# Attention and relation softmax on 28 partitions by 128 columns, in chunks of seven blocks

## The chip, the cores and the metric

The kernel runs on one core of one Trainium2 chip, with five engines: TensorE (matmuls; PE), VectorE (DVE), ScalarE (ACT), GpSimd (POOL) and SyncE (SP), which here only issues DMAs. The metric is the device time of one execution in microseconds, the median of several runs.

## What is computed

Four graph layers on 100000 nodes with 64 features and 50000 edges, sorted by destination. Each layer adds to x and normalizes. The change touches the second and the third, whose core is a softmax over the edges that end in one node:

```python
# layer 1 (attention)
z = feature @ W_out + b_out
e = gelu(s_src[src] + s_dst[dst])          # s_src = z @ attn_w[:64], s_dst = z @ attn_w[64:]
m = segment_max(e, dst); ex = exp(e - m[dst])
a = ex / max(segment_sum(ex, dst)[dst], 1e-20)
h = segment_sum(a[:, None] * z[src], dst) + (feature @ res_W + res_b)

# layer 2 (relations), proj[n, r] = nfeat[n] @ relation_weight[r]
att = sum(proj[src, etype] * tanh(proj[dst, etype] + efeat), axis=-1)
ex = exp(att - segment_max(att, dst)[dst]); a = ex / segment_sum(ex, dst)[dst]
h_nb = segment_sum(nfeat[src] * a[:, None], dst)
out = leaky_relu((nfeat + h_nb) @ fc.T) + leaky_relu((nfeat * h_nb) @ fc2.T)

x = layernorm(x + layer(x))                # after every layer
```

## The kernel before

The edges stand in slots: 98 blocks (`BLOCKS`) of 512 (`EDGE_BLOCK`), each of four tiles of 128 (`TILES`, `P`). Slots of one node follow each other, so a sum over a node's edges is a running sum along the slots that a flag resets.

The kernel is a row of stages, each an `nc.Block` with one instruction stream per engine. `over_turns` writes each stream: it takes (step, lag, blocks) and in turn T runs step n = T - lag of each, in the order in which they are listed. An engine works through its stream in order; semaphores tie the streams together. A lag is thus how many turns after its first load a block is dealt with, and the order inside a turn is that of the list.

**Attention stage** (`attention_phase`). GpSimd gathers the source rows of a block (four indirect DMAs). On TensorE a turn has `turn` (four transposes of rows into `t_rows_t`), `add_up` (lag X + 2: per tile two matmuls of 64 columns, with the tile of `scan` as the stationary operand), and `match` (the score of the destination: one matmul, the weights a column of scores in an otherwise empty 14 wide window `score_cols`, so that each block's scores land in its own partition of `score_t`, 14 x 512). On VectorE: `sum_up` (the running sum, which reads the turned rows), `match_source` and `keep_score` (the source's score), `weigh` (the gathered rows times their shares), and the normalization `powers`, `invert`, `mask`, `scale`. A block comes twice: first for its score, and X = CHUNK + 11 = 25 turns later weighed by its shares. There are thus 98 + 25 turns of running sums: a filling, a middle with both halves, and a tail with the second alone.

**Relation stage** (`relation_phase`), from the last block to the first. `sum_up` reads turned rows from PSUM and writes the running sum into `r_both_t`; ScalarE copies it (`copy`, r_scan); TensorE's `join` puts the gathered rows beside it; VectorE's `mask` makes five masked copies; TensorE's `project` multiplies them. The score is `match`: a matmul with a window of `ones_cols`, into `score_t`, 7 x 512. X = CH + 8 = 15 with CH = 7.

**Softmax** (class `Softmax`) works on chunks of CHUNK = 14 blocks in attention and CH = 7 in relations. A block is a partition, its 512 slots the columns. ScalarE's `keep` copies the scores out of PSUM (through Gelu in attention). VectorE raises the running maximum within rows (`raise_rows`), the row ends are turned by TensorE (`turn_ends`), a short scan runs over them (`run_peaks`), is turned back (`turn_peaks`), and the maximum is run again with its true start (`raise_all`). `soften` takes the differences, ScalarE's `weigh` the exponentials, and the sum goes the same way (`sum_rows`, `turn_sums`, `run_totals`, `turn_totals`, `sum_all`). `share_out` divides. `turn_shares` turns the shares so that an edge is a partition, four transposes. In attention VectorE's `weigh` reads them in PSUM (`share_t`); in relations `keep_shares` copies them to `own_share` first. `soft.after(lag, step, engine)` puts a step that many turns after the last block of a chunk.

## Time and profile before

| | |
|---|---|
| median of 3 runs | 5080.18 us (5079.29 to 5082.51) |
| the profiled execution: own time | 5083.74 us |
| its span, first to last instruction | 5081.9 us |
| busy over the span | PE 85%, DVE 66%, POOL 56%, ACT 37% |
| mean granted TensorE clock | 0.886 |

The profile lists, for each instruction, when it ran and what its engine waited for before it. PE is the matmul side of TensorE, PEld its loads of the stationary operand. [...] An fp32 matmul stands as two passes, a transpose as one. Stretches are given from the start of the span.

### The profile page before, as it was taken

What the parts mean: (1) busy time and instruction counts of PE and PEld (TensorE: products, weight loads), DVE (VectorE), ACT (ScalarE), POOL (GpSimd) and SP (SyncE); (2) the same over time, 40 slices, a digit from 0 to 9 for tenths busy, and PEclk for the clock granted to TensorE, in tenths of its full rate; (3) what the DMA queues carried; (4) which work ended last, traced back from release to release, by engine and by line L of the source; (5) the groups of instructions that cost most, each with busy time, mean ns of one, the idle gap of its engine ahead of it and who ended that gap; (6) DMA issues with size and microseconds to landing.
All of it is one profiled execution on the core that took longest, in us unless ns stands there. A gap on an engine that the chain in (4) does not pass through costs nothing. (4 is left out here: it accounts for less than half of the span.)

```text
span 5081.9 us, 79008 instructions
## 1 busy us (share of the span) xinstructions
PE 4321.3 (85%) x24557; PEld 2936.6 (58%) x24557; DVE 3370.7 (66%) x6947; ACT 1894.7 (37%) x3531; POOL 2834.3 (56%) x2859
## 2 busy tenths in 40 slices
PE   5989998999989997588887889899898677777666
PEld 1268887788867776166675455555555444444444
DVE  9967777667768887567765788888887633333332
ACT  0056666444445444011211245455454322222222
POOL 0066664776756665776613544444442167777777
PEclk9989999999989999666656989899899689988998
DMA  1079997899866675444423434344342132222221
GB/s 38 1 237 287 288 287 237 217 231 237 230 176 186 189 192 147 92 114 112 116 62 84 98 89 101 92 96 94 93 96 68 47 67 66 65 64 55 65 66 29
DMA packets 1124517, 649.04 MB, mean 128 GB/s; under 512 B 907542, under 2 KB 940589, under 8 KB 1124104
## 3 DMA queue, kind: packets, MB, share of 16 engines
q1 hardware_dynamic: 1036296, 555.84, 39.9%
q0 software_dynamic: 87808, 88.16, 8.8%
q8 instruction: 203, 3.33, 0.3%
q14 instruction: 210, 1.72, 0.1%
HBM read 384.69 MB, written 261.63 MB: 127 GB/s over the span
## 5 line engine op out<-in xcount | busy, mean ns | idle before, releaser
L2215 POOL DMA_INDIRECT r_got<-x_table,slot_idx x392 | 435.6, 1111 | 743.9 <-DVE r_both_t L2439 312.5
L1084 POOL DMA_INDIRECT o_rows<-in_x_dram,dst_idx x392 | 370.2, 944 | 468.6 <-POOLq L347 265.8
L2530 POOL DMA_INDIRECT m_rows<-x_table,slot_idx x392 | 376.1, 960 | 235.9 <-issue 118.8
L2669 DVE TENSOR_TENSOR_SCAN m_both<-m_keep,m_both,m_rows_t 128x512 f32<-128x512 bf16 x97 | 124.2, 1280 | 564.9 <-PE m_rows_t L2592 564.9
L1994 POOL DMA_INDIRECT t_got<-x_table,slot_idx x392 | 384.5, 981 | 188.7 <-issue 109.4
L1535 POOL DMA_INDIRECT b_rows<-h_table,slot_idx x392 | 369.6, 943 | 207.6 <-issue 91.5
L1346 POOL DMA_INDIRECT a_got<-node_table,src_idx x392 | 375.5, 958 | 194.8 <-DVE a_conv L1482 56.9
L2538 POOL DMA_INDIRECT out_dram<-s_res,put_out x392 | 390.6, 996 | 137.3 <-issue 111.7
L2314 PE MATMUL r_source_t<-r_masked,rel_pair 64*128 64x512 f32 x980 | 467.1, 622 | 0.0
L2316 PE MATMUL r_own_t<-r_masked,rel_pair 64*128 64x512 f32 x980 | 467.0, 622 | 0.0
L1238 ACT ACTIVATE s_square<-s_sum_t 128x256 f32<-128x256 f32 x392 | 149.4, 381 | 786.6 <-PE s_sum_t L2068 385.5
L2369 ACT ACTIVATE r_scan<-r_both_t 128x512 f32<-128x512 f32 (+1 forms) x113 | 67.3, 596 | 670.0 <-DVE r_both_t L2439 670.0
L2448 DVE SCALAR_TENSOR_TENSOR r_masked<-r_half,r_both_t 128x512 f32<-128x512 bf16 x490 | 300.9, 678 | 11.6 <-issue 6.0
L1040 DVE TENSOR_REDUCE n_power<-n_square 128x8 f32<-128x512 f32 x294 | 198.1, 674 | 166.2 <-ACT n_square L993 163.8
L2314 PEld LDWEIGHTS r_source_t<-r_masked,rel_pair 64*128 64x128 f32 x980 | 184.8, 197 | 211.0 <-issue 179.8
L1244 DVE TENSOR_REDUCE s_power<-s_square 128x4 f32<-128x256 f32 x392 | 162.7, 415 | 205.1 <-ACT s_square L1238 203.1
L2592 PE MATMUL m_rows_t<-ident,m_rows 128*128 128x128 f32 x392 | 76.1, 328 | 247.9 <-issue 247.9
L2439 DVE TENSOR_TENSOR_SCAN r_both_t<-r_keep,r_scan,r_rows_t 128x512 f32<-128x512 f32 (+1 forms) x112 | 143.9, 1284 | 158.5 <-PE r_rows_t L2292 158.2
L2639 ACT ACTIVATE m_hidden_t<-m_hidden_t,m_b 128x512 f32<-128x512 f32 x98 | 64.9, 662 | 474.5 <-PE m_hidden_t L2601 474.5
L891 PE MATMUL n_turned_t<-ident,n_rows 128*128 128x128 f32 x1176 | 185.8, 281 | 43.1 <-DMA n_rows<-x_table 29.5
L2068 PE MATMUL s_sum_t<-res_pair,t_scan 128*128 128x64 f32 x784 | 211.3, 365 | 0.0
L2592 PEld LDWEIGHTS m_rows_t<-ident,m_rows 128*128 128x128 f32 x392 | 51.0, 165 | 271.3 <-issue 271.1
(402 smaller groups left out, 12370.7 us busy)
## 6 DMA issues: line engine op xcount, KB each, us to landing
x_table<-n_res SPq DMA_DIRECT2D x196, 256.0 KB
n_rows<-x_table SPq DMA_DIRECT2D x196, 256.0 KB
x_table<-s_res SPq DMA_DIRECT2D x294, 128.0 KB
node_table<-n_wide SPq DMA_DIRECT2D x98, 272.0 KB, 4.0
h_table<-n_conv SPq DMA_DIRECT2D x98, 256.0 KB
x_table<-s_res SPq DMA_DIRECT2D x98, 256.0 KB
r_feats<-in_edge_attr_dram SPq DMA_DIRECT2D x390, 64.0 KB
n_rows<-in_x_dram SPq DMA_DIRECT2D x97, 256.0 KB
```

Of the source, the lines that this page charges most:

```text
L1040: nc.vector.tensor_reduce(self.power[:, n % 2], self.square[:, n % 2], AX_X, ALU.add).then_inc(self.powered[n], 1)
L1084: nc.gpsimd.indirect_dma_start(out=rows[:, n % 4, t, :], out_offset=None, in_=x, in_offset=bass.IndirectOffsetOnAxis(ap=dst_idx[:, n * TIL ...
L1346: nc.gpsimd.indirect_dma_start(out=got[:, n % 4, t, :], out_offset=None, in_=node_table, in_offset=bass.IndirectOffsetOnAxis(ap=src_idx[:, ...
L1535: nc.gpsimd.indirect_dma_start(out=rows[:, n % 4, t, 0:D], out_offset=None, in_=h_table, in_offset=bass.IndirectOffsetOnAxis(ap=slot_idx[: ...
L1994: nc.gpsimd.indirect_dma_start(out=got[:, n % RING, t, :], out_offset=None, in_=x1_table, in_offset=bass.IndirectOffsetOnAxis(ap=slot_idx[ ...
L2068: last = nc.tensor.matmul(to[:, t, :], scan[:, b % SCANS, k], res_pair[:, 1, :], start=False, stop=True, skip_group_check=True)
L2215: nc.gpsimd.indirect_dma_start(out=got[:, n % RING, t, :], out_offset=None, in_=x2_table, in_offset=bass.IndirectOffsetOnAxis(ap=slot_idx[ ...
L2314: nc.tensor.matmul(source_t[:, :], rel_pair[0:D, k, :], masked[0:D, n % 2, k, :], start=(k == 0), stop=(k == PAIRS - 1), skip_group_check= ...
L2316: last = nc.tensor.matmul(own_t[:, :], rel_pair[D:P, k, :], masked[D:P, n % 2, k, :], start=False, stop=(k == PAIRS - 1), skip_group_check ...
L2448: nc.vector.scalar_tensor_tensor(out=masked[:, n % 2, k, :], in0=half[:, n % 3, :], scalar=float(k), in1=both_t[:, :], op0=ALU.is_equal, o ...
L2530: nc.gpsimd.indirect_dma_start(out=rows[:, n % 4, t, 0:D], out_offset=None, in_=x3_table, in_offset=bass.IndirectOffsetOnAxis(ap=slot_idx[ ...
L2538: nc.gpsimd.indirect_dma_start(out=out, out_offset=bass.IndirectOffsetOnAxis(ap=put_out[:, n * TILES + t:n * TILES + t + 1], axis=0), in_= ...
```

## The change

Both stages now use chunks of seven blocks, and a row of the softmax is one tile of 128 edges: 7 x 4 = 28 partitions by 128 columns. In attention this makes fourteen chunks of seven; in relations the number of chunks stays fourteen.

The score is made by edge: the block's tile is the stationary operand and the score weights one moving column, so a tile's 128 scores land in one column of `score_t` (128 x 28). ScalarE keeps that (`kept_score`), and a new step `turn_scores` on TensorE turns it to 28 x 128 in PSUM, where VectorE reads it. In attention the source's scores are no longer added by four matmuls but by VectorE (`add_scores`), and there are two banks for `score_t`. The shares are turned by one transpose, and attention too copies them to `own_share` (`keep_shares`). X in attention is CHUNK + 10 = 17; several lags move by one. The lows of rows (`row_low`) come by tile.

```diff
-CHUNK = 14
+CHUNK = 7
@@ class Softmax
-            self.score_t = pb(c, "f_score_t", [chunk, EDGE_BLOCK])
+            self.score_t = [pb(c, f"f_score_t{h}", [P, rows]) for h in range(score_banks)]
-            self.score = sb(c, "f_score", [chunk, EDGE_BLOCK])
+            self.score = self.small_t[0:rows, 384:384 + P]
+            self.kept_score = sb(c, "f_kept_score", [P, 2, rows])
-            self.peak = sb(c, "f_peak", [chunk, EDGE_BLOCK + 1])
+            self.peak = sb(c, "f_peak", [rows, P + 1])
...
+        def turn_scores(self, pe, c):
+            pe.wait_ge(self.kept[c], self.kept.done(c))
             if c >= 1:
+                pe.wait_ge(self.shares_kept[c - 1], self.shares_kept.done(c - 1))
+            nc.tensor.transpose(self.score, self.kept_score[:, c % 2, :], ident[:, :]).then_inc(self.scores_turned[c], 1)
...
-            for t in range(TILES):
-                to = self.share_t[c % 2][:, t, :] if self.share_t else self.small_t[:, 128 + t * self.chunk:128 + (t + 1) * self.chunk]
-                last = nc.tensor.transpose(to, self.share[:, t * P:(t + 1) * P], ident[0:self.chunk, 0:self.chunk])
-            last.then_inc(self.shares_turned[c], 1)
+            nc.tensor.transpose(self.small_t[:, 320:320 + self.rows], self.share[:, :], ident[0:self.rows, 0:self.rows]).then_inc(self.shares_turned[c], 1)
@@ attention_phase
-        X = CHUNK + 11
+        X = CHUNK + 10
@@ attention, match
-                        if n % CHUNK == 0:
-                            if n // CHUNK - 1 >= 0:
-                                pe.wait_ge(soft.kept[n // CHUNK - 1], soft.kept.done(n // CHUNK - 1))
-                        nc.tensor.matmul(soft.score_t[:, :], soft.slide(score_cols, n), scan[:, n % SCANS, :],
-                                         start=(n % CHUNK == 0), stop=False, skip_group_check=True)
+                        if n // CHUNK >= 2:
+                            pe.wait_ge(score_added[n // CHUNK - 2], score_added.done(n // CHUNK - 2))
+                        for t in range(TILES):
+                            last = nc.tensor.matmul(soft.score_at(n, t), scan[:, n % SCANS, t * P:(t + 1) * P], score_col[:, :],
+                                                    start=True, stop=True, skip_group_check=True)
@@ attention, SyncE
-                    over_turns((load, 0, BLOCKS), (load_soft, 0, BLOCKS), soft.after(11, soft.store_betas, sp), (load_betas, X, BLOCKS),
+                    over_turns((load, 0, BLOCKS), (load_soft, 4, BLOCKS), soft.after(10, soft.store_betas, sp), (load_betas, X, BLOCKS),
@@ attention, VectorE
+                        nc.vector.tensor_tensor(whole_score[:, k % 2, :], soft.scores_of(k),
+                                                source_score[:, k % 2].rearrange("p j t -> p (j t)"), ALU.add).then_inc(score_added[k], 1)
-                    over_turns((invert, X + 3, BLOCKS), (weigh, X, BLOCKS), (sum_up, 1, BLOCKS + X), (match_source, 1, BLOCKS), (mask, X + 3, BLOCKS),
+                    over_turns(soft.after(10, keep_shares, dve), (invert, X + 3, BLOCKS), (weigh, X, BLOCKS), (sum_up, 1, BLOCKS + X), (match_source, 1, BLOCKS), (mask, X + 3, BLOCKS),
@@ relation, match
-                        last = nc.tensor.matmul(soft.score_t[:, :], soft.slide(ones_cols, n), pair[:, n % 2, :],
-                                                start=(n % CH == 0), stop=(n % CH == CH - 1), skip_group_check=True)
+                        for t in range(TILES):
+                            last = nc.tensor.matmul(soft.score_at(n, t), pair[:, n % 2, t * P:(t + 1) * P], ones[:, 0:1],
+                                                    start=True, stop=True, skip_group_check=True)
```

How the instructions stand, first TensorE in the middle of the attention stage, before, a turn with its score matmul (names: `t_rows_t` the turned rows, `s_sum_t` the sums of `add_up`, output partitions x columns at the end):

```order
L2047 MATMUL f_score_t<-t_scan,score_cols 14x512
L2039 MATMUL t_rows_t_4<-ident,t_rows 128x128 x4
L2063 MATMUL s_sum_t_4<-out_wide,ones_0 128x256
L2066 MATMUL s_sum_t_4<-w_out_cen,t_scan 128x64
L2068 MATMUL s_sum_t_4<-res_pair,t_scan 128x64
L2066 MATMUL s_sum_t_4<-w_out_cen,t_scan 128x64
```

and after, at the turns in which a chunk's scores and row ends are turned:

```order
L2053 MATMUL f_score_t_4<-score_col,t_scan 128x1 x4
L1792 MATMUL f_small_t<-ident,f_kept_score 28x128
L2045 MATMUL t_rows_t_4<-ident,t_rows 128x128 x4
L2064 MATMUL s_sum_t_4<-out_wide,ones_0 128x256
L2067 MATMUL s_sum_t_4<-w_out_cen,t_scan 128x64
L2069 MATMUL s_sum_t_4<-res_pair,t_scan 128x64
```

The one matmul of 512 columns has become four of one column; the rest of the turn stays.

VectorE in the attention stage, before, from the last operation of `share_out` on (in brackets the semaphores waited for; `f_tensor` is TensorE's, `f_vector` VectorE's own):

```order
L1922 TENSOR_TENSOR f_share<-f_share,f_weight 14x512 [waits f_vector]
L1926 TENSOR_SCALAR f_beta<-f_share 14x512 [waits f_beta_out_0,f_vector]
L1928 TENSOR_TENSOR f_beta<-f_beta,f_same 14x512 [waits f_vector]
L1265 RECIPROCAL s_scale<-s_deviation 128x4 [waits s_ready,s_rooted]
L2104 TENSOR_TENSOR t_rows<-t_got,f_share_t_4 128x4x64 [waits turned,gathered_3,f_tensor]
```

and after:

```order
L1930 TENSOR_TENSOR f_share<-f_share,f_weight 28x128 [waits f_vector]
L1934 TENSOR_SCALAR f_beta<-f_share 28x128 [waits f_beta_out_0,f_vector]
L1936 TENSOR_TENSOR f_beta<-f_beta,f_same 28x128 [waits f_vector]
L1953 COPY f_own_share<-f_small_t 128x28 [waits weighed,f_tensor]
L1262 RECIPROCAL s_scale<-s_deviation 128x4 [waits s_ready,s_rooted]
L2105 TENSOR_TENSOR t_rows<-t_got,f_own_share 128x4x64 [waits turned,gathered_1,f_vector]
L2123 SCALAR_TENSOR_TENSOR t_scan<-t_keep,t_scan,t_rows_t_4 128x512 [waits s_summed,same_in_1,scanned,beta_in_0,turned]
```

The copy of the shares, with its wait for TensorE, has come in at the head of the turn, ahead of the normalization, the weighing and the running sum (shown as SCALAR_TENSOR_TENSOR).

VectorE in the relation stage, where a chunk's shares are made, before:

```order
L1909 SCALAR_TENSOR_TENSOR f_total<-f_decay,f_small,f_weight 7x512 [waits f_tensor,f_vector]
L1914 TENSOR_SCALAR f_total<-f_total 7x512 [waits f_vector]
L1920 RECIPROCAL f_share<-f_total 7x512 [waits f_vector,f_tensor]
L1922 TENSOR_TENSOR f_share<-f_share,f_weight 7x512 [waits f_vector]
L1926 TENSOR_SCALAR f_beta<-f_share 7x512 [waits f_beta_out_1,f_vector]
L1928 TENSOR_TENSOR f_beta<-f_beta,f_same 7x512 [waits f_vector]
L2439 SCALAR_TENSOR_TENSOR r_both_t<-r_keep,r_scan,r_rows_t 128x512 [waits masks_made,same_in_3,copied,beta_in_0,turned]
```

and after:

```order
L1917 SCALAR_TENSOR_TENSOR f_total<-f_decay,f_small,f_weight 28x128 [waits f_tensor,f_vector]
L1922 TENSOR_SCALAR f_total<-f_total 28x128 [waits f_vector]
L1928 RECIPROCAL f_share<-f_total 28x128 [waits f_vector,f_tensor]
L1930 TENSOR_TENSOR f_share<-f_share,f_weight 28x128 [waits f_vector]
L1934 TENSOR_SCALAR f_beta<-f_share 28x128 [waits f_beta_out_1,f_vector]
L1936 TENSOR_TENSOR f_beta<-f_beta,f_same 28x128 [waits f_vector]
L2450 SCALAR_TENSOR_TENSOR r_both_t<-r_keep,r_scan,r_rows_t 128x512 [waits masks_made,same_in_3,copied,beta_in_0,turned]
```

Here only the sizes change; the next running sum stands behind them as before.

## Rows read from the trace of the kernel before

**Rows 1.** The page's first line.

```profile
span 5081.9 us, 79008 instructions
```

**Rows 2.** Stretches: length, busy us (count) of PE, PEld, DVE, ACT, POOL; PEclk, DMA.

```profile
2039.63:2104.08 64.45, 37.79 (x104) 12.25 (x104) 34.15 (x49) 1.96 (x2) 47.51 (x50) 0.70 0.45 103
2039.63:2700.11 660.48, 549.32 (x2475) 387.35 (x2475) 443.10 (x946) 111.99 (x246) 369.42 (x376) 0.63 0.41 97
2256.46:2338.41 81.95, 74.03 (x347) 51.81 (x347) 58.49 (x134) 16.59 (x36) 55.21 (x57) 0.65 0.48 114
2647.90:2682.90 35.00, 35.00 (x170) 34.50 (x169) 20.90 (x50) 5.45 (x16) 0.00 (x0) 0.50 0.24 62
3244.11:3332.83 88.72, 80.12 (x407) 46.99 (x406) 73.32 (x127) 44.40 (x67) 40.76 (x36) 0.90 0.40 95
2725.80:4021.70 1295.90, 1136.21 (x5672) 659.00 (x5672) 1032.74 (x1770) 585.24 (x909) 550.38 (x479) 0.90 0.38 89
```

**Rows 3.** Stretches, the same columns: five turns of the relation stage.

```profile
3254.57:3267.72 13.15, 12.52 (x64) 6.09 (x62) 12.95 (x24) 6.06 (x9) 6.41 (x6) 1.00 0.45 108
3267.72:3281.40 13.68, 11.62 (x53) 8.40 (x54) 9.44 (x17) 8.71 (x13) 5.36 (x5) 0.75 0.34 72
3281.40:3297.05 15.65, 12.65 (x66) 6.14 (x64) 15.28 (x25) 4.79 (x8) 6.69 (x5) 1.00 0.42 101
3297.05:3311.90 14.85, 12.80 (x57) 9.10 (x58) 9.94 (x18) 6.18 (x9) 5.37 (x5) 0.66 0.26 58
...
3322.36:3332.83 10.47, 10.17 (x57) 5.75 (x56) 8.23 (x15) 6.54 (x10) 5.90 (x6) 1.00 0.48 115
```

**Rows 4.** Timeline of the relation stage: start, us, engine, line, operation [idle before].

```profile
3269.78 0.91 PE L2299 MATMUL r_both_t<-ident,r_got 128*64 128x128 f32 x4 [2.39 <-ACT r_scan L2369]
...
3275.73 1.18 PE L2314 MATMUL r_source_t<-r_masked,rel_pair 64*128 64x512 f32 x1
...
3322.36 1.29 DVE L2439 TENSOR_TENSOR_SCAN r_both_t<-r_keep,r_scan,r_rows_t 128x512 f32<-128x512 f32 x1 [2.10 <-PE r_rows_t L2292]
...
3323.11 1.02 PE L2325 MATMUL f_score_t<-r_pair,ones_cols 128*7 128x512 f32 x2
...
3323.68 0.60 ACT L2369 ACTIVATE r_scan<-r_both_t 128x512 f32<-128x512 f32 x1 [4.29 <-DVE r_both_t L2439]
...
3324.44 0.60 PE L2299 MATMUL r_both_t<-ident,r_got 128*64 128x128 f32 x4 [0.30 <-ACT r_scan L2369]
...
3327.64 0.69 PE L2314 MATMUL r_source_t<-r_masked,rel_pair 64*128 64x512 f32 x1
```

**Rows 5.** Relation stage by line, VectorE: form, count | busy us, mean ns | idle before.

```profile
L1920 DVE RECIPROCAL f_share<-f_total 7x512 f32<-7x512 f32 x14 | 46.8, 3340 | 0.5
...
L1278 DVE TENSOR_TENSOR s_res<-s_sum_t,s_masked 128x256 f32<-128x256 f32 x95 | 40.3, 424 | 3.2
...
L1829 DVE TENSOR_TENSOR_SCAN f_peak<-f_low,f_peak,f_score 7x512 f32<-7x512 f32 x14 | 17.8, 1272 | 0.5
...
L1836 DVE TENSOR_TENSOR f_below<-f_score,f_peak 7x512 f32<-7x512 f32 x14 | 9.5, 679 | 0.5
...
L1815 DVE TENSOR_TENSOR_SCAN f_peaks<-f_row_low_row,f_peaks,f_small_t 1x7 f32<-1x7 f32 x13 | 2.7, 206 | 0.0
```

**Rows 6.** TensorE, 1.2 GHz: timeline row, and lines with min/median/max ns, first/last start.

```profile
2381.20 1.88 PE L2047 MATMUL f_score_t<-t_scan,score_cols 128*14 128x512 f32 x2
...
L731 PE MATMUL few_t<-ones,carried x4: 300/300/320, 22.4 to 22.9; 1*98 1x1 f32 x4
...
L2066 PE MATMUL s_sum_t<-w_out_cen,t_scan x8: 315/421/422, 2384.3 to 2386.9; 128*128 128x64 f32 x8
...
L1941 PE MATMUL f_share_t<-ident,f_share x4: 261/261/281, 2146.3 to 2146.6; 14*128 14x14 f32 x4
```

**Rows 7.** By line, VectorE: the clearing of the scan buffers of both stages.

```profile
L2095 DVE MEMSET t_scan<- 64x14848 f32 x1 | 12.4, 12432 | 3.0 <-issue 3.0
...
L2411 DVE MEMSET r_scan<- 64x10752 f32 x1 | 9.0, 9018 | 2.3 <-issue 2.3
```

205 lines of the change are left out of this document (103 added, 102 removed).

## Prediction

> **What bounds the kernel now.** The profiled execution spans 5081.9 us [rows 1]. The change touches two of its stages, so I read those, turn by turn: the granted clock and busy times of stretches first, then one turn in order of time, then the durations of the forms that change.
>
> The relation stage takes 1295.9 us from its first running sum to its last [rows 2]. Of seven turns, three take 10.47 us (one of them stands in the rows) and four take 13.15, 13.68, 15.65 and 14.85 us [rows 3]; the seven together take 88.72 us [rows 2]. These four are the turns in which a chunk's softmax passes through VectorE (lags 6 to 9). A turn without softmax is a loop through three engines [rows 4]: VectorE's running sum at 3322.36, ScalarE's copy at 3323.68, TensorE's join at 3324.44, then sums and projections until the next rows are turned. VectorE is busy 8.23 us of 10.47 there [rows 3], so it has 2.2 us to spare. In the turn of 15.65 us it is busy 15.28 us: the softmax has used up the spare time, and TensorE waits. There is a second cost. After such waits the granted clock falls: it is 0.75 and 0.66 in the turns of 13.68 and 14.85 us, 1.00 in the others [rows 3]. From join to first projection takes 3.20 us at 2.4 GHz, and 5.95 us after a wait of 2.39 us, when TensorE runs at 1.2 GHz [rows 4].
>
> The attention stage is different. Fourteen turns take 81.95 us, 5.85 us each, at a mean clock of 0.65, and TensorE is busy 74.03 us of it [rows 2]. TensorE is the limit, and its clock decides. In the tail, where only turning and adding up are left (eight turns, 35.00 us), it is busy all of the time and yet granted 0.50 throughout [rows 2]. So being busy is not what brings the clock to 2.4 GHz here: both operations are many short passes, each behind a weight load of its own. What the tail lacks against the stretch before is the score matmul of 512 columns.
>
> **The softmax operations.** On 7 or on 14 partitions by 512 columns an operation costs by its columns: the scan 1.27 us, a two-operand operation 0.68, the reciprocal 3.34 [rows 5]. The scan of 7 columns takes 0.21 us [rows 5], so 128 columns should take 0.21 + 121 x (1.27 - 0.21)/505 = 0.46 us. By the same way of a fixed part and a part by columns I take 0.28 us for two operands (0.42 at 256 columns) and 0.95 for the reciprocal. A chunk has four scans, five two-operand operations, two of one operand (0.2 each now) and a reciprocal: 5.1 + 3.4 + 0.8 + 3.3 = 12.6 us before, 1.8 + 1.4 + 0.4 + 0.95 = 4.6 us after.
>
> **Relation stage.** The chunk stays at seven blocks, so only the sizes and the score matmul change. Lag 6 keeps one scan, three two-operand operations and three small ones: 1.7 us, inside the spare 2.2. Lag 7 waits for ScalarE's exponentials and then needs 0.5 us: the cover just holds. Lag 8 has 2.5 us; it sticks out 0.3 us, and nothing at all if TensorE is late itself. On TensorE the small turns of lags 5 to 9 stand in the loop: about 10 passes and their waits, 1.7 us in a chunk. With the waits gone the clock should stay at 2.4 GHz in most turns; I leave 1.5 us a chunk for the turns in which it does not. So a chunk costs 7 x 10.47 + 0.3 + 1.7 + 1.5 = 76.7 us in place of 88.72: 12.0 us less, for the eleven chunks that run whole beside the projections, and I take 10 us for each of the three at the ends, whose turns are shorter: 132 + 30 = 162 us less. The excess that stays may be 1 to 6 us a chunk: 130 to 195 us less.
>
> The score matmul in this stage stands between the write and the join. Before, it is two passes from 3323.11 to 3324.13, and TensorE then waits 0.30 us for the copy [rows 4]. After, it is eight passes with a 128-wide weight load and one column. The running sum and the copy hide it either way: nothing gained in a plain turn, and nothing lost up to 0.3 us.
>
> **Attention stage, the score matmul.** Now it is on the path. Before: two passes, 1.88 us at 1.2 GHz [rows 6]. After: eight passes. The trace has a pass of this kind at 1.2 GHz, 98 weights wide and one column: four that start from 22.4 to 22.9 us, 0.17 apart, which for 128 wide is 0.22 [rows 6]. The sums (128 wide, 64 columns) stand in pairs with those of the next line; the eight of one line start from 2384.3 to 2386.9, with six of the other line between them, 13 steps of 0.20 [rows 6]. So eight passes are 1.6 to 1.8 us, as long as before. The lower bound is the turn of the shares, 128 wide and 14 columns: four from 2146.3 to 2146.6, 0.10 apart [rows 6], which would make 0.9 us with the last one's end. It is a transpose, so I take the 98-wide row.
>
> [...]
>
> **Attention stage, the clock.** With the 512 columns gone from every turn, each turn looks like the tail: short passes behind loads. I expect 0.50 all through. A turn is then 4.38 (a tail turn, 35.00/8) + 2.0 for the score matmul with its waits = 6.4 us, against 5.85 now: what is lost are the short turns at 2.4 GHz. A chunk adds 1.6 us of small passes on TensorE (seven stages, about 0.23 each with its wait). It also adds a new wait: the copy of the shares is now the first thing that VectorE does at lag 10, and waits for TensorE's last operation of that turn. Behind it on VectorE stand the weighing (0.42), the running sum (1.29) and the scaling (0.42 twice, with 0.4 of small ones) that TensorE's next turn needs: 3.1 us less the 0.9 in which TensorE turns rows, 2.2 us a chunk. So 7 x 6.4 + 1.6 + 2.2 = 48.6, 6.95 us a turn.
>
> **Attention stage, the count.** X falls from 25 to 17. Before: 122 steps from first to last running sum, 660.5 us [rows 2]. After: 16 of filling, which the gathers pace (GpSimd busy 47.5 us of 64.45 [rows 2]) and which I leave at 64.5; 81 full turns at 6.95, 563; 17 of tail at 4.38 and 5 us for the last chunks' softmax, 79.5. Sum 707, 46.5 us more. The clearing of the scan buffer before the first load goes from 14848 to 10752 columns, 12.4 to 9.0 us [rows 7]: 3.4 less. The seven more column loads ahead of it on SyncE (0.4 us each) end before the clearing does, and would show only if it were under 6 us. The match no longer waits at a chunk's start for ScalarE; that wait is in the 5.85, not in the 6.4, so it isn't counted twice. Together +43 us; from +15 (fewer waits) to +70.
>
> Preparation changes by some small DMAs and one memset less: nothing.
>
> **Sum.** -162 + 43 = -119 us. The profiled execution's own time is 5083.7 us (1.8 around its span of 5081.9), which gives 4964.7; the median of the runs lies 3.6 us below it, so I say **4961**. By the bounds of both stages its own range is 4900 to 5010.
>
> **Rivals.**
> - *The stalls go only half* (0.20). ScalarE's table loads delay the exponentials, or the shorter operations still leave TensorE a wait long enough to lose the clock once in each chunk: 2.75 us for the loss [rows 4] and some 3 us of waits stay. Then a chunk gives 6 us: 14 x 6 = 84, and the time is 5040. For it: even turns at full clock have only 2.2 us to spare.
> - *The weight load is short* (0.07), as for the transposes: 0.85 us less in each of 81 turns, 69 us: 4892. Against it: two rows of fp32 loads.
> - *Attention runs at 2.4 GHz* (0.06). Then VectorE sets the turn (58.49 us in 14 turns, 4.2 us [rows 2], with waits 4.5): 81 x 2.45 = 198 us less and some 15 in the tail: 4750. [...]
> - *Slower: the relation stage loses the clock in its plain turns* (0.09). The score matmul gave 1.02 us of full columns just ahead of the light part of the turn (join and sums). Without them the clock could fall there in every turn, at 2.75 us each: 98 x 2.75 = 270, and the time is 5231. It is slower than before from 43 such turns on (119/2.75). Against it: one write of 512 columns stays in each turn, and the projections stand from 3327.64 to near the turn's end [rows 4].
> - *The change doesn't do what it says* (0.03): if the operations on 28 partitions, now reading scores from PSUM, were no shorter, twice as many chunks in attention would cost 7 x 12.6 = 88 us more and nothing would go in the relation stage: 5210.
>
> **Numbers.** The forecast has 0.55. The range leaves out the case at 2.4 GHz, the slower one and the last (0.18 together) and reaches to the others: 4890 to 5050. A measurement of this kernel tells about 0.2%, 10 us, from no change. Faster by more: 0.55 + 0.20 + 0.07 + 0.06 less a little for a mixture, 0.87; slower 0.10; within 0.03.
>
> **What would show it.** Right: seven relation turns of 75 to 79 us with a clock near 1.00; scans of 28x128 near 0.46 us; attention turns of 6.4 us at 0.50, PE busy nearly all of the time, and the score matmul's eight passes in 1.7 us; the last running sum of attention some 45 us later after the first than the 660.5 of now. Wrong: a relation clock below 0.9, score passes 0.11 us apart, or attention at 1.00.

## The result, and the profile after

The changed kernel takes 5016.86 us (5016.41 to 5019.73, 3 runs) against 5080.18: ratio 0.9876, 95% interval 0.9854 to 0.9898. It is faster by 63 us. The forecast was 4961, 119 us faster; its range of 4890 to 5050 holds the time. The direction was right and the gain about half of what was forecast.

The first line of the page of after [rows 1]:

```profile
span 5015.1 us, 81559 instructions
```

Stretches of it. The columns are as in [rows 2]: from and to, length, busy us and count of PE, PEld, DVE, ACT and POOL, then PEclk (the clock granted to TensorE, as a share of its full clock), the DMA share and GB/s.

```profile
2032.61:2713.73 681.12, 632.03 (x3045) 610.27 (x3045) 419.95 (x1113) 146.24 (x301) 361.90 (x379) 0.50 0.40 94
2138.74:2600.65 461.91, 443.87 (x2150) 432.39 (x2150) 285.40 (x792) 108.18 (x221) 273.52 (x287) 0.50 0.43 102
2184.89:2277.19 92.30, 88.76 (x430) 86.47 (x430) 57.06 (x160) 21.64 (x45) 53.39 (x56) 0.50 0.42 102
2683.39:2709.62 26.23, 26.23 (x128) 25.86 (x127) 15.67 (x37) 4.09 (x12) 0.00 (x0) 0.50 0.27 61
...
2739.43:3954.28 1214.85, 1113.08 (x6232) 735.42 (x6232) 933.33 (x1770) 568.69 (x909) 545.22 (x479) 0.90 0.40 95
2739.43:2927.96 188.53, 159.19 (x756) 96.11 (x757) 100.90 (x157) 26.08 (x47) 92.47 (x92) 0.81 0.41 93
2980.80:3790.26 809.46, 762.29 (x4461) 507.95 (x4460) 665.16 (x1270) 431.32 (x670) 407.63 (x350) 0.94 0.44 104
```

The first two rows are the attention stage and its 70 middle turns, then fourteen turns and six turns of the tail. The last three are the relation stage, its first eighteen turns, and seventy turns (ten chunks) in its middle. The same stretches of before that [rows 2] do not hold:

```profile
2137.34:2548.14 410.80, 361.00 (x1654) 247.69 (x1654) 288.41 (x646) 81.40 (x173) 286.97 (x292) 0.65 0.48 112
...
2725.80:2900.43 174.63, 142.66 (x667) 70.80 (x668) 109.49 (x157) 27.51 (x47) 96.03 (x92) 0.92 0.43 100
2957.01:3844.36 887.35, 801.14 (x4061) 470.10 (x4060) 733.17 (x1271) 443.95 (x670) 409.90 (x350) 0.90 0.40 95
```

So the span fell by 66.8 us like this (the medians differ by 63.3, since the profiled execution of before was 3.6 above its median):

| | before | after | change | forecast |
|---|---|---|---|---|
| attention, first to last running sum | 660.5 | 681.1 | +20.6 | +46.5 |
| relations, first eighteen turns | 174.6 | 188.5 | +13.9 | |
| relations, ten chunks in the middle | 887.4 | 809.5 | -77.9 | |
| relations, the rest | 233.9 | 216.9 | -17.0 | |
| relations, all | 1295.9 | 1214.9 | -81.0 | -162 |
| start of attention | 2039.6 | 2032.6 | -7.0 | -3.4 |

After the relation stage nothing moved by more than 0.6 us. Of the earlier start, the smaller clearing explains 3.4 (9.0 us in place of 12.4, [rows 7]); the rest is of the size by which this moment differs between runs: among the kernels below that are equal up to there (all but that with chunks of fourteen) it lies between 2033.9 and 2039.8.

The traces record the granted clock as a share alone. The texts on record write 2.4 GHz for a share of 1.00 and 1.2 GHz for one of 0.50, and are to be read so: from join to first projection [rows 4] the share is 1.00 in the 3.20 us and 0.51 in the 5.95. What the two shares are worth can be estimated from starts in before, where a bf16 matmul of 512 columns is followed by the next after 0.22 us at 1.00 and after 0.43 us at 0.50, some 2.4 and 1.2 columns in a nanosecond:

```profile
4206.15 0.38 PE L2608 MATMUL m_new_t<-m_count,split 128*128 128x512 bf16 x1
4206.37 1.02 PE L2609 MATMUL m_new_t<-m_both,u_w_low 128*128 128x512 f32 x2
```
```profile
4078.46 0.59 PE L2608 MATMUL m_new_t<-m_count,split 128*128 128x512 bf16 x1
4078.89 0.59 PE L2609 MATMUL m_new_t<-m_both,u_w_low 128*128 128x512 f32 x1
```

Four turns of the relation stage of after that answer to [rows 3], from one chunk:

```profile
3415.43:3426.96 11.53, 11.07 (x68) 7.17 (x67) 11.33 (x24) 6.06 (x9) 6.29 (x6) 1.00 0.42 103
3426.96:3440.69 13.73, 12.82 (x62) 8.57 (x61) 9.94 (x17) 7.95 (x13) 5.90 (x5) 0.75 0.36 87
3440.69:3452.68 11.99, 11.53 (x73) 7.42 (x71) 11.62 (x26) 4.79 (x8) 5.90 (x5) 1.00 0.44 104
3452.68:3463.50 10.82, 9.51 (x61) 6.45 (x61) 8.34 (x17) 6.06 (x9) 5.60 (x5) 1.00 0.45 98
```

The turn of 15.65 us with VectorE busy 15.28 is gone: the longest busy time here is 11.62 (12.83 over the ten chunks). In this chunk one fall of the clock is left of two. Not every chunk is like it: in the ten chunks of before 20 turns have a clock of 0.75 or less, two in each; in those of after 16 turns have a clock of 0.86 or less, one to three in each, and a chunk takes 79.5 to 84.2 us.

TensorE and VectorE in attention, by time (start, us, engine, line, operation, idle before), where the shares of a chunk are copied:

```profile
2228.41 1.81 PE L2053 MATMUL f_score_t<-score_col,t_scan 128*128 128x1 f32 x8
2230.15 0.30 PE L1947 MATMUL f_small_t<-ident,f_share 28*128 28x28 f32 x1
2231.23 1.09 PE L2045 MATMUL t_rows_t<-ident,t_rows 128*128 128x128 f32 x4 [0.77 <-issue]
2233.31 0.37 PE L2064 MATMUL s_sum_t<-out_wide,ones 128*128 128x256 bf16 x1 [0.99 <-DVE s_res L1275]
...
2230.49 0.19 DVE L1953 COPY f_own_share<-f_small_t 128x28 f32<-128x28 f32 x1 [3.65 <-PE f_small_t L1947]
2230.70 0.43 DVE L2105 TENSOR_TENSOR t_rows<-t_got,f_own_share 128x256 f32<-128x256 f32 x1
2231.04 1.27 DVE L2123 TENSOR_TENSOR_SCAN t_scan<-t_keep,t_scan,t_rows_t 128x512 f32<-128x512 f32 x1
```

The eight passes of the score take 1.81 us at a granted clock of 0.50, where the old two took 1.88 [rows 6]. VectorE waits 3.65 us for the turned shares, and behind that TensorE is idle for 0.77 and 0.99 us.

### The profile page after: what moved, and what is told of

Read it like the earlier page. It is cut to its first block and busy times, and to the rows that moved or that the text cites. A ratio compares the mean times of both kernels' runs of the same rounds, so it can differ in the third digit from the quotient of the medians.

```text
span 5015.1 us, 81559 instructions
## 1 busy us (share of the span) xinstructions
PE 4373.6 (87%) x25475; PEld 3236.8 (65%) x25687; DVE 3245.4 (65%) x7112; ACT 1912.4 (38%) x3586; POOL 2820.4 (56%) x2859
## 5 line engine op out<-in xcount | busy, mean ns | idle before, releaser
L2000 POOL DMA_INDIRECT t_got<-x_table,slot_idx x392 | 374.4, 955 | 247.9 <-DVE t_scan L2123 100.2
L2326 PE MATMUL r_source_t<-r_masked,rel_pair 64*128 64x512 f32 x980 | 484.4, 641 | 0.0
L2328 PE MATMUL r_own_t<-r_masked,rel_pair 64*128 64x512 f32 x980 | 484.3, 641 | 0.0
L2069 PE MATMUL s_sum_t<-res_pair,t_scan 128*128 128x64 f32 x784 | 248.7, 421 | 0.0
L2067 PE MATMUL s_sum_t<-w_out_cen,t_scan 128*128 128x64 f32 x784 | 238.2, 408 | 0.0
```

The costliest lines, as they stand in the source:

```text
L2000: nc.gpsimd.indirect_dma_start(out=got[:, n % RING, t, :], out_offset=None, in_=x1_table, in_offset=bass.IndirectOffsetOnAxis(ap=slot_idx[ ...
L2067: nc.tensor.matmul(to[:, t, :], scan[:, n % SCANS, k], w_out_cen[:, :], start=False, stop=False, skip_group_check=True)
L2069: last = nc.tensor.matmul(to[:, t, :], scan[:, b % SCANS, k], res_pair[:, 1, :], start=False, stop=True, skip_group_check=True)
L2326: nc.tensor.matmul(source_t[:, :], rel_pair[0:D, k, :], masked[0:D, n % 2, k, :], start=(k == 0), stop=(k == PAIRS - 1), skip_group_check= ...
L2328: last = nc.tensor.matmul(own_t[:, :], rel_pair[D:P, k, :], masked[D:P, n % 2, k, :], start=False, stop=(k == PAIRS - 1), skip_group_check ...
```

## Experiments

Of each edit the lines that matter are shown; the buffers that take the unused outputs are left out.

### The relation stage: columns beside the score

```diff
@@ relation, match
+                        nc.tensor.matmul(soft.score_t[0][0:7, 64:512], ones[:, 0:7], pair[:, n % 2, 0:448],
+                                         start=True, stop=True, skip_group_check=True)
                         for t in range(TILES):
```

> The changed kernel, and in the relation stage one more fp32 matmul of 448 columns ahead of each block's score matmul, its output unused (as many full columns as the old score matmul had, within 12%). Theory 1: the relation stage lost its clock for want of those columns. Then the filling turns go from 10.4 to about 8.9 us and the clock there from a mean of 0.8 to 1.00, and most of the turns of 14.1 us in the chunks fall to about 12; against that up to 0.4 us a turn, where the matmul sticks out of the 0.46 us that TensorE waits before the join. Relation stage 1180 to 1200 us in place of 1214.9, time about 4990. Theory 2: the clock falls because TensorE waits for VectorE in the softmax turns and for the transfers in the filling, whatever stands in the score's place. Then nothing comes back, the plain turns cost up to 0.4 us more, and the time is 5020 to 5055.

Measured: 5020.03 us, 0.9873 (0.9855 to 0.9891): no change against 5016.86. Its first eighteen turns, one filling turn, and the ten chunks:

```profile
2741.76:2914.24 172.48, 150.31 (x786) 82.86 (x787) 101.01 (x157) 26.19 (x47) 93.03 (x93) 0.94 0.44 102
2818.30:2827.32 9.02, 8.34 (x46) 4.59 (x46) 5.07 (x7) 1.19 (x2) 4.81 (x6) 1.00 0.46 104
...
2963.75:3796.02 832.27, 824.24 (x4601) 501.60 (x4600) 661.86 (x1270) 431.43 (x670) 405.86 (x350) 0.95 0.42 101
```

The same filling turn of before took 8.94 us at 1.00, that of after 10.29 at 0.83:

```profile
2790.62:2799.56 8.94, 7.83 (x38) 3.69 (x38) 5.07 (x7) 1.19 (x2) 5.08 (x6) 1.00 0.46 106
```
```profile
2810.60:2820.89 10.29, 8.97 (x46) 5.66 (x45) 5.07 (x7) 1.19 (x2) 5.10 (x5) 0.83 0.42 92
```

In the filling theory 1 holds: with the columns back the clock is back, and 188.5 us become 172.5. In the chunks the matmul costs more than the clock gives: 832.3 against 809.5. The score and it are longer than the wait they stand in (the plain turns take 10.9 to 11.4 us in place of 10.46), and turns of 13 us with a fall of the clock are new: 18 turns of the ten chunks have one, against 16. Together the two effects nearly cancel: the stage takes 1223.1 us in place of 1214.9.

### The relation stage: the same columns where TensorE waits

```diff
@@ relation, join
+                        if (n < 17 and n % CH not in (2, 3)) or n % CH in (5, 6, 0, 1):
+                            nc.tensor.matmul(soft.score_t[0][0:7, 64:512], ones[:, 0:7],
+                                             rel_pair[:, 0:4, :].rearrange("p k d -> p (k d)")[:, 0:448],
+                                             start=True, stop=True, skip_group_check=True)
                         pe.wait_ge(gathered[n], gathered.done(n))
                         pe.wait_ge(copied[n], copied.done(n))
```

> The changed kernel, and in the relation stage one fp32 matmul of 448 columns, its output unused, just ahead of the join, where TensorE waits, in twelve of the seventeen filling turns and in four of every seven turns after them (those in which the softmax holds up VectorE). Theory 1: the clock falls in these turns because TensorE has too few columns there, and the wait has room for them. Then the filling gives back 12 to 16 us and the turns of 14.1 us become 12, some 30 us: stage 1170 us in place of 1214.9, time 4970 to 4975. Theory 2: the clock falls by the wait itself. Then only the filling gains, or nothing: 5000 to 5017.

Measured: 4982.24 us, 0.9799 (0.9781 to 0.9817), 34.6 less than after. The stage is 1181.28 us. Its ten chunks, one of the seven among them that have no fall of the clock, and the turns that answer to the second and third of the four above:

```profile
2975.01:3763.76 788.75, 763.46 (x4541) 489.29 (x4540) 660.23 (x1270) 431.13 (x670) 394.81 (x350) 0.98 0.44 106
3372.35:3450.29 77.94, 75.07 (x455) 48.09 (x454) 66.18 (x127) 43.12 (x67) 39.17 (x35) 1.00 0.45 109
3415.67:3427.50 11.83, 11.77 (x73) 7.49 (x71) 9.85 (x18) 7.94 (x13) 5.90 (x5) 1.00 0.43 112
3427.50:3439.47 11.97, 10.99 (x68) 6.61 (x67) 11.60 (x26) 4.79 (x8) 5.90 (x5) 1.00 0.40 94
```

In the first of these turns, the added matmul (start, us) and the join behind it, which waits for nothing:

```profile
3416.75 0.92 PE L2309 MATMUL f_score_t<-rel_pair,ones 128*7 128x448 f32 x2
3417.72 0.60 PE L2315 MATMUL r_both_t<-ident,r_got 128*64 128x128 f32 x4
```

In the turn of 13.73 us the clock now stays at 1.00 and it takes 11.83. The stage lies between the two theories, nearer to the first: the chunks gave 20.7 us of the 30, the first eighteen turns 9 of 12 to 16. In the ten chunks 4 turns have a fall of the clock, where after had 16. The seven chunks without one take 77.4 to 78.0 us each, of which 0.35 is a filler in a turn that is plain otherwise (10.81 for 10.46). That is still 4.2 to 4.7 above seven turns of 10.46 us, so something else is left in them (see the last section).

### Attention: the 512 columns beside the new score

```diff
@@ attention, match
+                        nc.tensor.matmul(full_t[0:14, :], ident[:, 0:14], scan[:, n % SCANS, :],
+                                         start=True, stop=True, skip_group_check=True)
                         for t in range(TILES):
```

> The changed kernel, and in the attention stage one more fp32 matmul of 512 columns on the block's running sums ahead of each score, its output unused: the old score matmul beside the new one. Theory 1: the 512 columns were what brought the clock back to 2.4 GHz in the old kernel. Then the mean clock of the stage is 0.65 to 0.9 and not 0.50, and a full turn takes 5.5 to 7 us though it has more work: stage 600 to 730 us against 681, time 4935 to 5065. Theory 2: the clock is held down by the waits or by the weight loads. Then it stays at 0.50, the turn grows by the matmul's 1.9 us, and the time is about 5017 + 98 x 1.9 = 5200.

Measured: 5181.78 us, 1.0198 (1.0181 to 1.0215). The 70 middle turns:

```profile
2150.94:2753.32 602.38, 584.34 (x2290) 446.58 (x2290) 285.94 (x792) 108.12 (x220) 266.28 (x280) 0.50 0.32 78
```

Theory 1 falls: the clock stays at 0.50 (0.52 over the whole stage, with the filling), and the stage grows by 163 us; the time is 18 us under the 5200 of theory 2. That the 512 columns were missing is not enough of a reason.

### Attention: the old form of the score beside the new softmax

```diff
@@ attention, match
-                        for t in range(TILES):
-                            last = nc.tensor.matmul(soft.score_at(n, t), scan[:, n % SCANS, t * P:(t + 1) * P], score_col[:, :],
-                                                    start=True, stop=True, skip_group_check=True)
+                        nc.tensor.matmul(full_t[0:14, :], ident[:, 0:14], scan[:, n % SCANS, :],
+                                         start=True, stop=True, skip_group_check=True)
                         if n % CHUNK == CHUNK - 1:
+                            last = nc.tensor.matmul(soft.scores_of(n // CHUNK), ident[:, :], ones[:, 0:soft.rows],
+                                                    start=True, stop=True, skip_group_check=True)
```

> The changed kernel with the score of the attention stage in its old form alone: one fp32 matmul of 512 columns on each block's running sums. The four one-column matmuls are left out (the softmax works on a constant in their place, written once a chunk), so the time is that of the old form of the score beside the new softmax. Theory 1: what the stage lost is the clock, and the new form took it, since its eight loads and passes fill 1.8 us with hardly a column. Then the mean clock is 0.6 to 0.7 again, the stage takes 620 to 650 us in place of 681, and the time is 4955 to 4985. Theory 2: the small passes and waits of twice as many chunks took the clock. Then it stays near 0.50 and the time is 5010 to 5025.

This kernel leaves out the scores, so it gives a time and no usable output. Measured: 4910.05 us, 0.9657 (0.9638 to 0.9675), 106.8 less than after and below the range of theory 1. The middle turns:

```profile
2139.88:2502.69 362.81, 330.68 (x1750) 231.07 (x1750) 279.13 (x791) 107.48 (x221) 275.93 (x286) 0.76 0.54 129
```

Here the clock is at 0.76, higher than the 0.65 of before. Together with the run before it this says: the clock is lost because the eight loads and passes of the new score stand in every turn, not because twice as many chunks do, and it is not given back by putting 512 columns next to them. A turn is 5.18 us, against 5.87 in before and 6.60 in after. So in attention the rest of the change (the softmax above all, and the source's scores on VectorE) is worth 0.7 us a turn, and the new form of the score costs 1.4. What it is in these passes (their loads, their number, their single column) no run separates.

### Attention: the copy of the shares

```diff
@@ attention, VectorE
-                    over_turns(soft.after(10, keep_shares, dve), (invert, X + 3, BLOCKS), (weigh, X, BLOCKS), (sum_up, 1, BLOCKS + X),
+                    over_turns((invert, X + 3, BLOCKS), (weigh, X, BLOCKS), (sum_up, 1, BLOCKS + X),
...
-                               soft.after(9, soft.sum_all, dve), soft.after(9, soft.share_out, dve))
+                               soft.after(9, soft.sum_all, dve), soft.after(9, soft.share_out, dve), soft.after(10, keep_shares, dve))
```

> The changed kernel with the copy of the shares moved in VectorE's order of the attention stage: from the head of its turn, where it waits for TensorE's last operation of that turn, to the end of the same turn. Theory 1, the step of the prediction: that wait holds up the weighing and the running sum and costs 2.2 us a chunk; then 14 chunks give back some 30 us, 4987. Theory 2: TensorE is the limit at 1.2 GHz and makes up the wait in the next turns; then nothing, 5012 to 5020.

Measured: 4994.86 us, 0.983 (0.9814 to 0.9846), 22.0 less than after. The copy by line (form, count, busy us, mean ns, idle before), in after and then here, and last the middle turns here:

```profile
L1953 DVE COPY f_own_share<-f_small_t 128x28 f32<-128x28 f32 x14 | 2.6, 185 | 43.5 <-PE f_small_t L1947 43.5
```
```profile
L1953 DVE COPY f_own_share<-f_small_t 128x28 f32<-128x28 f32 x14 | 2.6, 186 | 5.5 <-PE f_small_t L1947 5.5
```
```profile
2137.40:2579.24 441.84, 441.84 (x2152) 433.92 (x2151) 285.10 (x791) 108.11 (x220) 276.49 (x290) 0.50 0.44 107
```

VectorE waited 3.1 us for it in each chunk, now 0.4. Ten chunks are 20.1 us shorter, 2.0 each, for the 2.2 forecast, and the stage 23.7 in place of some 30. Theory 1 holds in its mechanism; the time is 8 us above its 4987. TensorE is now busy in all of the 441.84 us, at 0.50.

### Attention: chunks of fourteen

```diff
-CHUNK = 7
+CHUNK = 14
```

> The changed kernel with chunks of fourteen blocks in attention again (56 partitions by 128 columns, X = 24; the relation stage keeps seven). Theory 1, the prediction's count: a chunk costs 3.8 us of its own and a turn at the ends less than a full one. Seven chunks less give 27 us, seven turns more at the ends cost 14 us, the larger clearing 3.4 us: 5005 to 5010. Theory 2: a chunk costs nothing of its own on the path; then 17 us more, 5034.

Measured: 5024.09 us, 0.9886 (0.9869 to 0.9903), between the two theories. The stage takes 683.22 us. Seven turns of the filling, four turns without any work on a chunk, and a whole chunk of fourteen turns:

```profile
2057.28:2092.62 35.34, 19.75 (x84) 16.94 (x84) 14.97 (x21) 0.00 (x0) 26.64 (x29) 0.50 0.32 78
...
2326.48:2350.80 24.32, 24.32 (x118) 24.07 (x118) 13.60 (x33) 2.73 (x8) 17.32 (x19) 0.50 0.48 112
2311.85:2401.11 89.26, 87.49 (x418) 85.68 (x418) 52.14 (x136) 15.63 (x36) 53.26 (x56) 0.50 0.44 105
```

A turn without a chunk's work is 6.08 us, so a chunk adds 89.26 - 14 x 6.08 = 4.1 us here, and 46.15 - 7 x 6.08 = 3.6 in after (92.30 us are two of its chunks). The price of a chunk was about right (3.8), and half as many chunks save 14 x 3.6 - 7 x 4.1 = 21.7 us, for 27 expected. The seven more turns at each end in place of full ones cost 7 x (5.05 + 4.37 - 6.08) = 23.4 us, for 14 expected. What the count had wrong is above all the filling: its turns take 5.05 us, not the 4.0 that the prediction spread over all of them. Together that is 1.7 us more; the stage grew by 2.1.

### Attention: what lifts the clock and what holds it

The first of these two has two fillers a turn and, once a chunk, two matmuls of 512 columns; the second has only the latter. Both have the late copy.

```diff
@@ attention, TensorE
+                    def filler(n, of=192, times=1):
+                        for _ in range(times):
+                            nc.tensor.matmul(full_t[0:14, 0:of], ident[:, 0:14],
+                                             rel_pair[:, 0:4, :].rearrange("p k d -> p (k d)")[:, 0:of],
+                                             start=True, stop=True, skip_group_check=True)
+                    def burst(eng, k):
+                        filler(0, 512, 2)
...
-                    over_turns((turn, 1, BLOCKS + X), (add_up, X + 2, BLOCKS), (match, 2, BLOCKS),
+                    over_turns((turn, 1, BLOCKS + X), (filler, 1, BLOCKS + X), (add_up, X + 2, BLOCKS), (match, 2, BLOCKS), (filler, 2, BLOCKS),
...
-                               soft.after(10, turn_shares, pe))
+                               soft.after(10, turn_shares, pe), soft.after(10, burst, pe))
```

> The kernel with the late copy of the shares, and in the attention stage fillers on TensorE whose output is unused: a fp32 matmul of 192 columns behind the turn of the rows and another behind the score, and once a chunk, behind the turn of the shares, two of 512 columns. Theory 1: at 2.4 GHz a turn of this stage is short enough that its columns and the fillers' hold the clock, and it is only the rise that needs dense work. Then the mean clock is 0.8 or more, a turn is about 5 us, the stage takes 540 to 600 us in place of 657, and the time is 4880 to 4940. Theory 2: the waits of the softmax turns bring the clock down whatever stands beside them. Then it is back at 0.50 soon after each dense piece, the fillers cost some 1.3 us a turn, and the time is 5080 to 5130.

> The kernel with the late copy of the shares and once a chunk, behind the turn of the shares, two fp32 matmuls of 512 columns, but without the two fillers of 192 columns in each turn. Theory 1: dense work lifts the clock, but the turns of the new kernel have too few columns to hold it at 2.4 GHz. Then the clock rises behind the dense piece and falls within the next turn or two: mean clock 0.55 to 0.7, stage 630 to 670 us, time 4970 to 5010. Theory 2: once up, the clock stays up until a wait; the fillers did nothing. Then it is as with them: a stage of 550 to 590 us, time 4890 to 4930.

Measured: 4900.14 us, 0.9641 (0.9624 to 0.9657) with the fillers, and 4889.32, 0.9625 (0.961 to 0.964) with the dense piece alone; both against 4994.86 with the late copy. The middle turns of the first, then of the second with three pieces of them:

```profile
2137.74:2510.04 372.30, 368.90 (x2490) 281.31 (x2489) 278.46 (x791) 108.92 (x222) 279.89 (x282) 0.87 0.52 126
```
```profile
2137.57:2495.05 357.48, 344.67 (x2192) 306.87 (x2191) 278.18 (x791) 108.05 (x220) 272.14 (x281) 0.73 0.55 131
...
2218.50:2231.50 13.00, 12.56 (x115) 12.19 (x114) 12.20 (x39) 3.75 (x9) 9.97 (x10) 1.00 0.69 180
2232.50:2251.50 19.00, 19.00 (x89) 17.20 (x89) 13.21 (x37) 6.06 (x11) 14.43 (x16) 0.50 0.38 86
2252.80:2272.50 19.70, 17.89 (x163) 17.25 (x163) 17.46 (x49) 6.41 (x15) 15.00 (x16) 1.00 0.69 168
```

TensorE in the second, at the border of the last two pieces:

```profile
2249.63 3.21 PE L2076 MATMUL t_full_t<-rel_pair,ident 128*14 128x512 f32 x4
2252.78 0.66 PE L2046 MATMUL t_rows_t<-ident,t_rows 128*128 128x128 f32 x4
```

The clock rises right behind the dense piece (the turn of rows takes 0.66 us at 2252.78, 1.09 in after) and stays up for three to five turns, then falls and waits for the next piece. So theory 1 of the second run is right about the clock (0.70 over the stage) and wrong about the time (4889 for at least 4970): I had counted on one or two turns. Theory 1 of the first run came out in clock, stage (562.87 us) and time. The fillers do hold the clock (0.87), but a turn at a granted clock of 1.00 has no room for them: the stage takes 562.87 us with them and 552.15 without, so they cost more than the clock brings.

### Both stages together

Each has the late copy and the relation stage's fillers. The first has the two fillers and two dense matmuls in attention; the second adds 384 columns in each of two waiting turns and a third dense matmul; the third has 96 columns a turn, 256 in the waiting turns and two dense matmuls; the fourth has no fillers and two dense matmuls at lags 7 and 10.

> The fillers of both stages together: those of the run with the held clock in attention and the late copy of the shares (it took 4900.1) and those ahead of the join in the relation stage (34.7 us less than the changed kernel). If the two stages are independent, 4900.1 - 34.7 = 4865.5, between 4858 and 4873. If the gain of one depends on how the other stands, less: over 4880.

> As the run before, with one 384-column filler more in each of the two turns of a chunk in which TensorE waits for the sums and totals of the attention softmax, and three in place of two matmuls of 512 columns behind the turn of the shares. Theory 1: the clock of attention is lost in the softmax turns for want of columns, and three stretches of 24 to 51 us at 1.2 GHz follow since two matmuls did not always suffice for the rise. Then hardly a stretch is lost, the mean clock is 0.95 or more, and the time is 4835 to 4860. Theory 2: these losses come from the waits alone; then the clock is as before, the added work costs 2 us a chunk, and the time is 4870 to 4895.

> The late copy of the shares, the fillers of the relation stage, and in attention a filler of 96 columns a turn behind the score (in place of two of 192), 256 columns in each of the two turns of a chunk that wait for the sums and totals, and two of 512 behind the turn of the shares. Theory 1: at 2.4 GHz a turn has almost the columns that hold the clock, so a small filler does it, and without the 0.8 us of the larger ones a turn falls from 5.0 to about 4.3 us: mean clock 0.9 or more, attention stage 500 to 525 us, time 4805 to 4830. Theory 2: the small filler holds nothing; the clock falls after each dense piece as without it: stage 545 to 560 us, time 4845 to 4870.

> The late copy of the shares, the fillers of the relation stage, and in attention two fp32 matmuls of 512 columns twice a chunk (at lags 7 and 10) and no filler in the plain turns. Theory 1: a dense piece brings 14 to 20 us at 2.4 GHz and costs 2 to 3.5 us; a second one in the chunk fills most of what was left at 1.2 GHz (17 us a chunk). Then the mean clock is 0.85 or more, the stage takes 515 to 540 us in place of 552, and the time is 4820 to 4843. Theory 2: the second piece falls where the clock is still up or the softmax waits bring it down at once; then it only costs, and the time is 4855 to 4890.

| | us | ratio to before, 95% |
|---|---|---|
| fillers, both stages | 4866.39 | 0.9571 (0.9556 to 0.9587) |
| more of them | 4851.61 | 0.956 (0.9544 to 0.9575) |
| small fillers | 4856.72 | 0.9564 (0.9551 to 0.9577) |
| two dense pieces | 4844.88 | 0.9539 (0.9526 to 0.9552) |

The attention stage in the second and in the fourth:

```profile
2035.31:2583.88 548.57, 540.04 (x3611) 387.08 (x3612) 411.85 (x1112) 145.93 (x301) 370.29 (x379) 0.91 0.49 117
```
```profile
2035.16:2585.14 549.98, 509.15 (x3160) 426.18 (x3160) 409.92 (x1113) 146.17 (x301) 367.21 (x379) 0.75 0.48 117
```

The sum of the two stages' gains (4865.5) came out to a microsecond. With more fillers the time is in the range of theory 1, the clock is under it (0.91 over the stage, 0.97 over its middle, for 0.95 or more). The small fillers missed theirs (4805 to 4830): the clock is 0.76 over the stage, and they gained nothing over the dense piece alone (4889.3 - 34.6 = 4854.7). The second dense piece missed too: the clock is 0.75 and the stage 549.98 us against 552.15 with one piece, so it gained hardly more than it cost, and the time of 4844.88 lies just above its range while clock and stage are far from theirs (0.85 or more, 515 to 540 us). The two ways, a clock of 0.91 with fillers and one of 0.75 without, come to the same stage.

These versions do useless work and are still up to 4.6% faster than before and 3.4% faster than after. They show what the clock is worth here; useful work in a denser form might bring more, which no run shows.

## Why the prediction came out as it did

- **Softmax operations, 12.6 to 4.6 us a chunk.** Right in attention. By line, the reciprocal took 941 ns (forecast 0.95), the scan 469 (0.46), two operands 280 (0.28):

```profile
L1928 DVE RECIPROCAL f_share<-f_total 28x128 f32<-28x128 f32 x14 | 13.2, 941 | 0.5
...
L1837 DVE TENSOR_TENSOR_SCAN f_peak<-f_low,f_peak,f_small_t 28x128 f32<-28x128 f32 x14 | 6.6, 469 | 0.5
...
L1930 DVE TENSOR_TENSOR f_share<-f_share,f_weight 28x128 f32<-28x128 f32 x14 | 3.9, 280 | 0.5
```

In the relation stage three or four of them were longer (last section), and all of a chunk's take 6.9 us, not 4.6. Before, they took 13.8 there and not 12.6, since one was longer too.

- **Relation stage, 76.7 us a chunk** (its terms add up to 76.8). This step failed in size: ten chunks took 80.9 each. The forecast put 3.5 us on top of seven plain turns (0.3 for VectorE, 1.7 for TensorE's small passes, 1.5 for the clock); it was 7.7. A chunk without a fall of the clock took 77.4 to 78.0 us with the fillers, 0.35 of it a filler. So some 3.6 of the 7.7 went with the clock, forecast 1.5: shown by the fillers. The other 4.1 or so are VectorE and the small passes, forecast 2.0; how they divide is read from durations alone. The rival of stalls that go only half had a fall of the clock in each chunk, 6 us less a chunk and 84 us in all; the clock fell 16 times in ten chunks, and the stage gained 7.8 a chunk and 81.0 in all. Of what it named, a table load of 1.28 us does stand right ahead of the exponentials (in after at 3434.46, they begin at 3435.76); what it costs no run shows. That the clock falls behind a long enough wait is not shown: in before it fell to 0.50 behind a wait of 2.39 us and within one of 4.54 us (they end at 3269.78 and 3299.10), in after behind one of 0.91 us (3429.02), but not behind one of 1.31 (3454.74). So the stage went by that rival in its size, while the time of 5017 lies between its 5040 and the forecast, for attention cost less than both assumed.
- **The ends of the relation stage, 30 us less.** Wrong in sign for the filling: +13.9 us. All that lies outside the ten chunks gave 3.1 us (17.0 - 13.9), where the forecast had 42 (an eleventh chunk's 12, and 30). That is 39 of the 81 us that the stage stayed short of the forecast; the ten chunks are the other 42. I had looked for a fall of the clock in plain turns, as the slower rival, and spoken against it with the write of 512 columns that stays in each turn. A filling turn has no such write. There the rival's mechanism ran, at 1.4 us a turn (10.29 against 8.94), and the added columns took it away. In the plain turns of the ten chunks the clock is 1.00 in 28 of 30, nearly as the forecast had it; two fell to 0.86 and took 12.1 us.
- **The relation stage's match, hidden.** Right: eight passes take 0.95 us, and TensorE waits 0.46 before the join in a plain turn, where it was 0.30 [rows 4].
- **Attention, the score's passes.** Right: 1.81 us, forecast 1.6 to 1.8. A pass takes 0.23 us, where the rival of the short weight load, taken from the transposed shares (0.10 apart, [rows 6]), had 0.11. The row of 98 columns at 22.4 us on which the forecast rested is put under the lower clock in [rows 6], but the profile records no clock before 68 us; the level was taken from durations, and the 0.23 us measured at 0.50 in attention (0.12 at 1.00, in the relation stage's eight passes of 0.95 us) bears it out.
- **Attention, the clock.** Right: 0.50 over the whole stage. The reason given was that without the 512 columns a turn is short passes behind loads. The missing columns alone were not it: with them back beside the new score the clock stayed at 0.50, and it rose without the new score's passes, or for some turns behind a dense piece.
- **Attention, the count.** Forecast 48.6 us a chunk, measured 46.2. The plain turn was mis-sized: 6.08 us in place of 6.4, because the score adds 1.7 us to a tail turn of 4.37, not 2.0. The chunk's own 3.6 (forecast 3.8), with the wait for the shares in it (2.0 by experiment, forecast 2.2), was right. That is 7 x 0.32 + 0.2 = 2.4 us a chunk, over 81 turns 28 us; the ends took some 2 us more than forecast: +20.6 for +46.5.

Two errors of opposite sign met: the relation stage gained 81 us less than forecast, attention lost 26 less, and its start came 3.6 earlier than forecast. The relation stage's 81 us lie outside its own range (130 to 195), so that the sum came out no further off is in part luck: with attention as forecast the time would have been some 5043. (The range from both stages' bounds should have reached to 5020, -130 + 70, and not to 5010; nothing rests on it.)

## What to carry to other kernels

When a matmul is turned round so that the large tile becomes the stationary operand, count what the clock does, not only its own time: here, in attention, the new form was as long as the old one and the kernel took 107 us more with it. A stretch whose clock hangs on one operation is to be looked for in each regime of a stage, its filling too, for the operation that holds the clock in the middle may be absent there (its columns were worth 16 us in the filling here). And before an order of steps is accepted, move each waiting instruction to the last place where its result is still in time: one line gave 22 us.

## What the runs showed of the hardware

**A busy TensorE at half its clock.** With the late copy TensorE is busy 441.84 of 441.84 us and granted 0.50 in all of it, so busy time, as the profile's column has it, did not raise the clock here. A piece of 3.21 us of 512-column matmuls brought 1.00 in the same stream of work (1.00 from 2252.80 to 2272.50, behind 0.50 from 2232.50 to 2251.50).

**A VectorE operation that is longer with GpSimd's beside it.** In the relation stage the sum of a chunk's weights (a scan of 28 x 128, 0.42 us in attention) takes 1.79 us in every chunk (min, median, max ns of ten):

```profile
L1876 DVE TENSOR_TENSOR_SCAN f_total<-f_decay,f_weight x10: 1790/1796/1798, 3033.2 to 3762.7; 28x128 f32<-28x128 f32 x10
```

One of them by time, with GpSimd beside it:

```profile
3114.28 1.79 DVE L1876 TENSOR_TENSOR_SCAN f_total<-f_decay,f_weight 28x128 f32<-28x128 f32 x1 [1.85 <-ACT f_small L1869]
3114.50 1.28 POOL L2236 TENSOR_TENSOR r_pair<-r_picked,r_bent 128x512 f32<-128x512 f32 x1
```

GpSimd's product of 1.28 us begins 0.22 us after it, and the scan ends 0.29 us after that. The excess, 1.37 us, is about the product's length. The last scan (two chunks of ten, 2.1 and 2.2 us) and the share (seven, 0.95 us) are longer in some chunks too, 0.8 us a chunk more on average. In before it was another operation, again with GpSimd's product beside it:

```profile
3264.32 1.96 DVE L1839 TENSOR_TENSOR f_fall<-f_peak,f_low 7x512 f32<-7x512 f32 x1
...
3264.45 1.27 POOL L2224 TENSOR_TENSOR r_pair<-r_picked,r_bent 128x512 f32<-128x512 f32 x1
```

It took 1.96 us, where its kind takes 0.68 [rows 5]. The scans and the share that were long have two inputs in SBUF, and the reciprocal, with one, took 0.94 us in both stages, though the product began beside it in seven chunks of ten. The guard (the lower bound on the sum, one input) was long once in ten chunks, 1.84 us with the product beside it; in the nine others no product was beside it and it took 0.21. That these long operations are what makes up the 2.3 us between 4.6 and 6.9 is read from durations; no run took it away.
